# Layer norm and offsets of layer 1 by halves, window positions in parts of two and six tiles

**Profiler page.** How to read it: one execution, slowest core, us unless ns; L and a number is a source line. 1 busy time by engine, 2 the same in 40 slices (tenths; PEclk the granted TensorE clock), 3 DMA queues, 4 the chain that set the end, 5 groups by cost and what they waited for, 6 DMA issues and landing times.

```text
span 686.3 us, 11929 instructions
## 1 busy us (share of the span) xinstructions
PE 584.1 (85%) x4295; PEld 443.6 (65%) x4295; DVE 519.9 (76%) x881; ACT 400.0 (58%) x660; POOL 348.3 (51%) x274
## 2 busy tenths in 40 slices
PE   5659999999999689999962667878756899999997
PEld 3436777778887557777741444555535678888885
DVE  5987999777877675777787197898885877777776
ACT  2606555665777456777733587675732556666663
POOL 0758667777888342233102078798891623333300
PEclk9978999999999679999986556575655799999999
DMA  9901000000000600000611510000100000000001
GB/s 328 305 9 32 1 0 1 1 0 1 1 0 1 245 1 0 1 1 0 194 52 12 36 39 25 27 26 25 37 13 5 0 1 0 1 1 0 1 1 31
DMA packets 37346, 25.07 MB, mean 37 GB/s; under 512 B 21428, under 2 KB 29792, under 8 KB 36772
## 3 DMA queue, kind: packets, MB, share of 16 engines
q1 hardware_dynamic: 37140, 23.54, 12.4%
q10 hardware_dynamic: 144, 0.72, 0.3%
HBM read 22.86 MB, written 1.40 MB: 35 GB/s over the span
## 4 chain that ended last, share of the span: by engine, by line
PE 73%; DVE 13%; ACT 7%; issue 3%; DMA 2%; POOL 1%; SPq 0%; DVEq 0%; ACTq 0%; POOLq 0%
PE ps L1410 17%; PE ps L1411 17%; PE ps L1412 17%; DVE mx L900 4%; PE ps L1708 3%; PE ps L1738 3%; PE ps L1438 2%; PE ps L1685 2%; ACT hat L763 2%; ACT attT L794 2%; PE ps L1749 2%; PE ps L1502 1%; PE ps L1393 1%; PE ps L1584 1%; PE ps L1585 1%
## 5 line engine op out<-in xcount | busy, mean ns | idle before, releaser
L526 POOL TENSOR_TENSOR pTl<-pT,pTh 128x512 fp32r<-128x512 f32 (+1 forms) x102 | 130.2, 1292 | 38.0 <-ACT pTh L670 35.3
L1081 DVE TENSOR_TENSOR hl<-ps,hh 128x512 fp32r<-128x512 f32 x128 | 86.2, 685 | 31.3 <-ACT hh L711 30.6
L669 ACT ACTIVATE pT<-ps 128x512 f32<-128x512 f32 (+1 forms) x102 | 61.2, 600 | 60.2 <-DVE ps L965 54.6
L464 POOL CAST wh<-w 128x512 fp32r<-128x512 f32 x32 | 19.3, 613 | 136.4 <-PE ps L1412 136.4
L1410 PE MATMUL ps<-lnTl,wh 128*128 128x512 f32 x192 | 77.9, 406 | 2.0 <-POOL wl L454 1.0
L1411 PE MATMUL ps<-lnTh,wl 128*128 128x512 f32 x192 | 77.2, 402 | 0.0
L1412 PE MATMUL ps<-lnTh,wh 128*128 128x512 f32 x192 | 77.1, 402 | 0.0
L827 ACT ACTIVATE sg<-ps,late 128x512 f32<-128x512 f32 x64 | 44.2, 690 | 49.0 <-PE ps L1412 48.9
L939 DVE TENSOR_TENSOR ps<-ps,pT 128x512 f32<-128x512 f32 x100 | 69.1, 691 | 2.7 <-ACT pT L669 0.7
L1377 DVE SCALAR_TENSOR_TENSOR ps<-ps,late,sg 128x512 f32<-128x512 f32 x64 | 48.3, 756 | 28.9 <-ACT sg L827 28.9
L711 ACT CAST hh<-ps 128x512 fp32r<-128x512 f32 x112 | 65.4, 584 | 4.9 <-DVE ps L1377 4.9
(11 more groups left out here) (213 smaller groups left out, 1358.0 us busy)
## 6 DMA issues: line engine op xcount, KB each, us to landing
w<-in_w SPq DMA_DIRECT2D x3, 2048.0 KB, 8.7
ctxT<-in_ctxT SPq DMA_DIRECT2D x3, 1024.0 KB, 10.2
vwin<-window_values SPq DMA_DIRECT2D x16, 192.0 KB, 2.9
late<-in_late SPq DMA_DIRECT2D x1, 1048.5 KB, 13.3
early<-in_early ACTq DMA_DIRECT2D x1, 705.5 KB, 6.5
xres<-in_x SPq DMA_DIRECT2D x1, 512.0 KB, 5.9
window_values<-vst SPq DMA_DIRECT2D x1, 512.0 KB
out_x<-xres SPq DMA_DIRECT2D x2, 256.0 KB, 2.4
```

Of the source, the lines that this page charges most:

```text
L526: pool.tensor_tensor(pTl[0:n, j % NPB, :], pT[0:n, j % NPB, :], pTh[0:n, j % NPB, :].bitcast(F32), ALU.subtract).then_inc(s_pl, 1)
L669: act.activation(pT[0:n, j % NPB, :], ps[0:n, score_bank(j), :], ACT.Exp).then_inc(s_p, 1)
L1081: dve.tensor_tensor(hl[:, n % 2, c, :], raw, hh[:, n % 2, c, :].bitcast(F32), ALU.subtract).then_inc(s_hl, 1)
```

**Starting point.**

| | us |
|---|---|
| median of 3 runs | 687.83 (687.34 to 690.44) |
| profiled execution, its own time | 688.47 |
| its span | 686.3 |
| start of the first residual add of layer 0's experts | 353.51 |
| flag computed (VectorE, line 1353) | 390.95 |
| first product of the loop on GpSimd (line 564) | 398.15 |

**Computes.**

```python
x = x + _L0_ffn_ref(_layernorm(x), ...)
# _L1_xattn_ref(ctx, ctx, _layernorm(x), ...): H = 16 heads, NK = 5 samples
Qp = jnp.einsum('bqd,ed->bqe', q, Wq) + bq
off = jnp.einsum('bqd,ed->bqe', Qp, Woff) + boff
loc_x = jnp.mod(ref + off + loc, sign_lens[:, None, None, None])
xg = loc_x / (key_len - 1) * 2.0 - 1.0
ix = ((xg + 1.0) * key_len - 1.0) / 2.0
x0 = jnp.floor(ix); dx = ix - x0
sk = 0.5 * ((1 - dx) * Kh[x0] + dx * Kh[x0 + 1])      # the same for sv
attn = softmax(einsum('bhqd,bhqkd->bhqk', Qh / sqrt(HD), sk))
ctx = einsum('bhqk,bhqkd->bhqd', attn, sv)
return ctx @ Wo.T + bo
```

**Modification.** The layer norm ahead of layer 1's attention is computed half by half, and so are its turning, the queries and the offsets. The positions are computed in a part of two tiles and a part of six. Of the first part SyncE stores and loads two of the four groups of heads and ScalarE's queue the other two; all of the second part is on SyncE. `xb` has a semaphore for each part in place of one for each quarter. TensorE does the scores of the first batch and the count ahead of the first turn; the distances, the turn and the hat of the second batch move behind the branch on the flag.

```diff
+PART = [(0, 2), (2, TT)]
...
-        s_ok, s_okn, s_flag, s_xst, s_xb = sem("ok"), sem("okn"), sem("flag"), sem("xst"), [sem(f"xb{k}") for k in range(4)]
+        s_ok, s_okn, s_flag, s_xst, s_xb = sem("ok"), sem("okn"), sem("flag"), [sem("xst0"), sem("xst1")], [sem("xb0"), sem("xb1")]
...
+        def store_positions(eng, k, groups):
+
+            a, b = PART[k]
+            eng.wait_ge(s_pos, k + 1)
+            for c in groups:
+                eng.dma_start(xpos[c].rearrange("(i p) r -> p i r", p=P)[:, a:b, :],
+                              xq[:, a:b, c * HG * NK:(c + 1) * HG * NK]).then_inc(s_xst[k], 16)
+
+        def load_positions(eng, k, groups):
+
+            a, b = (i * P // QB for i in PART[k])
+            eng.wait_ge(s_xst[k], 16 * CG)
+            for c in groups:
+                eng.dma_start(xb[c * P // CG:(c + 1) * P // CG, a:b, :],
+                              bass.AP(xpos.tensor, (c * T + a * QB) * HG * NK,
+                                      [[NK, P // CG], [QB * HG * NK, b - a], [1, NK]])).then_inc(s_xb[k], 16)
...
+            store_positions(sp, 0, range(CG // 2))
+            load_positions(sp, 0, range(CG // 2))
+            store_positions(sp, 1, range(CG))
+            load_positions(sp, 1, range(CG))
...
-                pool.wait_ge(s_xb[k], 16 * CG)
+                pool.wait_ge(s_xb[min(k, 1)], 16 * CG)
...
-            split_positions(1)
             pool.wait_ge(s_flag, 1)
             near = pool.value_load(flag[0:1, 0:1], min_val=0, max_val=1)
             with pool.If(near == 1):
+                split_positions(1)
...
-            def layernorm(n):
-                act.wait_ge(s_var, n + 1)
-                act.activation(sd[:], mv[:, :, 1], ACT.Sqrt).then_inc(s_sd, 1)
-
-            def turned(n):
-                for h in range(NH):
+            def layernorm(n, at=0, tiles=slice(0, TT)):
+                act.wait_ge(s_var, VARS[n] + at + 1)
+                act.activation(sd[:, tiles], mv[:, tiles, 1], ACT.Sqrt).then_inc(s_sd, 1)
+
+            def turned(n, halves=range(NH)):
...
-            layernorm(2)
-            turned(2)
             for h in range(NH):
+                layernorm(2, h, slice(NTH * h, NTH * (h + 1)))
+            for h in range(NH):
+                turned(2, [h])
...
+            store_positions(act, 0, range(CG // 2, CG))
+            queries(0, range(HG - 1))
+            load_positions(act, 0, range(CG // 2, CG))
+            queries(0, [HG - 1])
             turned_positions(0)
             distances(0)
             hats(0)
-            distances(1)
-            turned_positions(1)
-            hats(1)
             act.wait_ge(s_flag, 1)
             near = act.value_load(flag[0:1, 0:1], min_val=0, max_val=1)
             with act.If(near == 1):
+                distances(1)
+                turned_positions(1)
+                hats(1)
...
+            def half_moments(h):
+
+                tiles = range(NTH * h, NTH * (h + 1))
+                link(statistics(xres, tiles))
+                for i in tiles:
+                    last = dve.bn_aggr(mv[:, i, :], stats[:, i, :])
+                link(last)
+                ts = slice(NTH * h, NTH * (h + 1))
+                dve.tensor_scalar(mv[:, ts, 1], mv[:, ts, 1], EPS, None, ALU.add).then_inc(s_var, 1)
+
+            def half_normalised(n, h):
+
+                ts = slice(NTH * h, NTH * (h + 1))
+                dve.wait_ge(s_sd, VARS[n] + h + 1)
+                link(dve.reciprocal(rstd[:, ts], sd[:, ts]))
+                for i in range(NTH * h, NTH * (h + 1)):
+                    dve.tensor_scalar(xn[:, i, :], xres[:, i, :], mv[:, i, 0:1], rstd[:, i:i + 1], ALU.subtract,
+                                      ALU.mult).then_inc(s_xn, 1)
...
+            add_experts(0, 0)
+            dve.wait_ge(s_x, 1)
+            half_moments(0)
+            add_experts(0, 1)
+            half_normalised(2, 0)
+            dve.wait_ge(s_x, 2)
+            half_moments(1)
+            half_normalised(2, 1)
...
+            def positions(k):
+
+                first, end = PART[k]
+                ts, n = slice(first, end), end - first
+                ht, ha, hy, hc, hr, hv = (ap[:, first * HK:end * HK] for ap in pos)
...
+                for h in range(first // NTH, -(-end // NTH)):
+                    a, b = max(first, NTH * h), min(end, NTH * (h + 1))
+                    dve.wait_ge(s_off, h + 1)
+                    link(dve.tensor_tensor(tiles(ht)[:, a - first:b - first, :],
+                                           ps[:, h, (a - NTH * h) * HK:(b - NTH * h) * HK].rearrange("p (i j) -> p i j", j=HK),
+                                           la("boff").unsqueeze(1).to_broadcast([P, b - a, HK]), ALU.add))
...
-            turn(2)
             for h in range(NH):
+                tiles = range(NTH * h, NTH * (h + 1))
+                turn(2, tiles)
                 pe.wait_ge(s_lnT, 2 * NH + h + 1)
                 pe.matmul(ps[:, 2 + h, :], la("wqT"), lnT[:, h * HALF:(h + 1) * HALF], start=True, stop=True).then_inc(s_qp, 1)
-            for i in range(TT):
-                pe.wait_ge(s_qps, i // 4 + 1)
-                last = pe.matmul(ps[:, i // 4, (i % 4) * HK:(i % 4 + 1) * HK], qpT[:, i * P:(i + 1) * P], la("woffT"),
-                                 start=True, stop=True)
-                if i % 4 == 3:
-                    last.then_inc(s_off, 1)
+                pe.wait_ge(s_qps, h + 1)
+                for i in tiles:
+                    last = pe.matmul(ps[:, h, (i % 4) * HK:(i % 4 + 1) * HK], qpT[:, i * P:(i + 1) * P], la("woffT"),
+                                     start=True, stop=True)
+                last.then_inc(s_off, 1)
...
-                    pe.wait_ge(s_pos, g + 1)
+                    pe.wait_ge(s_pos, len(PART))
...
+            scores(0)
+            for k in range(len(PART)):
+                pe.wait_ge(s_ok, k + 1)
+                last = pe.matmul(ps[0:1, 7, 0:1], okc[:, k:k + 1], ea("one"), start=(k == 0), stop=(k == len(PART) - 1))
+            last.then_inc(s_okn, 1)
             turn_positions(0)
-            scores(0)
             distances(0)
-            distances(1)
-            turn_positions(1)
-            for h in range(NH):
-                pe.wait_ge(s_ok, h + 1)
-                last = pe.matmul(ps[0:1, 7, 0:1], okc[:, h:h + 1], ea("one"), start=(h == 0), stop=(h == NH - 1))
-            last.then_inc(s_okn, 1)
             pe.wait_ge(s_flag, 1)
             near = pe.value_load(flag[0:1, 0:1], min_val=0, max_val=1)
             with pe.If(near == 1):
...
                                              attT[:, g % 2, b, cs], start=True, stop=True)
                     last.then_inc(s_av, 1)
 
+                distances(1)
+                turn_positions(1)
                 scores(1)
```

More of the change, by code:

```diff
@@ L180, in xattn_ffn_kernel @@
         ctxoT = sb("ctxoT", [P, T])
-        okc = sb("okc", [P, NH])
+        okc = sb("okc", [P, len(PART)])
         with ExitStack() as near:
@@ L306, in xattn_ffn_kernel @@
         GATE_BANK = [4, 6]
+        VARS = [0, 1, 2, 4]
         MATS = [[(w1_0, 0), (w2_0, 2)], [(w1_1, 0), (w2_1, 1), (w3_1, 2)]]
@@ L393, in _ @@
             sp.dma_start(w3_1[:], w3_1_in.rearrange("e (c p) d -> p e c d", p=P)).then_inc(in_w1[2], 16)
-            n = NBLK // 4
-            for h in range(NH):
[L397 to L407, removed]
+            store_positions(sp, 0, range(CG // 2))
+            load_positions(sp, 0, range(CG // 2))
+            store_positions(sp, 1, range(CG))
+            load_positions(sp, 1, range(CG))
             sp.wait_ge(s_flag, 1)
@@ L420, in _ @@
                 sp.wait_ge(s_qb, HG)
-                sp.wait_ge(s_hat, 2)
-                for k in range(4):
+                sp.wait_ge(s_hat, 1)
+                sp.wait_ge(s_picks, 1)
+                for k in range(2):
                     sp.wait_ge(s_xb[k], 16 * CG)
@@ L554, in _ @@
             with pool.If(near == 1):
+                split_positions(1)
                 for g in range(NBATCH):
                     if g == 0:
-                        pool.wait_ge(s_xst, 16 * NH * CG)
+                        for k in range(2):
+                            pool.wait_ge(s_xst[k], 16 * CG)
                     if g in (1, 2):
@@ L591, in _ @@
             act.dma_start(early[:], early_in).then_inc(in_early, 16)
-            def layernorm(n):
-                act.wait_ge(s_var, n + 1)
-                act.activation(sd[:], mv[:, :, 1], ACT.Sqrt).then_inc(s_sd, 1)
-            def turned(n):
-                for h in range(NH):
+            def layernorm(n, at=0, tiles=slice(0, TT)):
+                act.wait_ge(s_var, VARS[n] + at + 1)
+                act.activation(sd[:, tiles], mv[:, tiles, 1], ACT.Sqrt).then_inc(s_sd, 1)
+            def turned(n, halves=range(NH)):
+                for h in halves:
                     act.wait_ge(s_xnT, NH * n + h + 1)
@@ L778, in _ @@
             act.wait_ge(s_qps, NH)
-            queries(0, range(HG))
```

(54 more changed lines are left out.)

**Effect.** New time over old: 1.0047, so close to no change.

The changed kernel takes 691.45 us, median of 19 runs (690.31 to 696.16); the kernel before, measured beside it, 688.22 us (687.15 to 693.20). The ratio is 1.0047, with a 95% interval from 1.0032 to 1.0062: slower by about 3.2 us. The time lies above the predicted range, which ended at 689.6 us. By its ratio the change is still within the half per cent to which the prediction gave 0.72; "slower by over 0.5%" had been given one in ten. The profiled execution took 691.45 us, its span is 689.6 us.

What follows compares the result with a forecast made beforehand. The prediction held the kernel latency-bound where the change acts, by a serial chain up to the loop's first GpSimd product. 1 us lost at the second xrow and 1.8 us gained after it net about 0.8 us: 687.0 us, range 684.4 to 689.6.

Steps and rivals of the forecast that it cites:

- slower by over 0.5%: Outcome for the whole kernel's time, given 0.10, beside 0.72 within 0.5% and 0.18 faster by over 0.5%.
- the start of the first GpSimd product: Sixteen-batch loop: what counts is how much earlier than 398.15 us its GpSimd product starts; net gain about 0.8 us.
- the early first part and the early flag: Ahead of the loop: first quarter of xb near 375.5 instead of 379.3 us, flag some 12 us earlier; loop cannot use this.
- from the copy of the second `xrow` to the first product: Last stretch before the loop's GpSimd product: 5.6 us instead of 7.4, a gain of 1.8 us.
- the six-tile positions: Second part, ahead of its loads: positions done near 374 us, their stores land near 381 us.
- The load of the six-tile part: Load into xb after the stores: twelve old 20 KB pieces at a similar rate, landing near 389.5 us.
- The end of the six-tile positions: Second part's positions chain, before its stores: done near 374 us.
- a gain of 1 us at the first offsets: Start of the stage, ahead of the positions: first offsets ready about 1 us earlier.
- the strongest way to the other side: Six-tile load well below the old rate, landing near 394 us: everything 3.5 to 4 us later, time 691.5 us.
- the steps behind the load: From load landing near 389.5 us to second xrow near 391.6 us, then 5.6 us to the GpSimd product.
- The first hat: Ahead of the loop, after the first quarter of xb: comes 4 us earlier.

Runs made afterwards that it cites:

- both undone: Changed kernel with layer norm, turning, queries and offsets whole as before, and the second quarter loaded separately with its own semaphore: 685.23 us, ratio 0.9943 to the kernel before.

**Why the prediction was wrong.**

**The main cause.** The changed kernel is 0.47% slower, 3.2 us, because the second quarter of the positions (256 tokens of `xb`) was put into the six-tile part and waits for the transfers of all six tiles, while TensorE and ScalarE have its turn and its copy ahead of the second hat, the second scores and the first exponential. That is their program order: the first two batches don't read this quarter, but they stand behind it. GpSimd sat idle for 16.29 us before it and VectorE for 9.27 us until the first exponential was done. The quarter lands at 393.84 us, 10.4 us after its loads are first issued. With nothing changed but that its 256 tokens are loaded first, by 20 KB transfers with a semaphore of their own, it lands 4.6 us after the first issue, the loop starts 5.1 us earlier and the time is 0.9981 of the kernel before instead of 1.0047. With equal parts of four tiles, and all else as changed, the second quarter comes with the first part and the time is 0.9992. Either undoing removes the loss.

**The account.** By the distance from the first residual add to the first product of the loop, the change is three steps, each the difference of two kernels that ran, so that they add up by themselves. Two queues, the small first part and the early flag, with layer norm whole and the second quarter by itself: 44.64 to 41.26 us, a gain of 3.38, which no run splits further. The layer norm and queries by halves: 41.26 to 43.12, a loss of 1.86. The load as one piece: 43.12 to 48.23, a loss of 5.11 (with the layer norm whole it is 46.67 - 41.26 = 5.41). The sum is a loss of 3.59 us.

**What was right.** That what counts is the start of the first GpSimd product. That the early first part and the early flag do not by themselves start the loop sooner, since its start hangs on the second quarter. That from the copy of the second `xrow` to the first product only 5.6 us are needed instead of 7.4, because flag and first product are long done: it was 401.69 - 396.02 = 5.67 us. And that the six-tile positions need some 7 us from the end of the computation to the end of the store: it was 6.6.

**What was wrong: two terms of the sum.** The product was predicted at 397.2 us and came at 401.69.

- The load of the six-tile part. The prediction took twelve of the old 20 KB pieces at the old issue rate and put the landing 8.5 us after the stores (381 to 389.5). It took 10.4 us (383.45 to 393.84), 1.9 more. The four large transfers were issued in 5.51 us, but the last of them took 6.76 us from issue to landing instead of 3.06, with the DMA engines busy for 0.7 or more of nearly all that time. The bytes themselves came at about the rate forecast: the last packet of 20 bytes (one row of five positions) ended at 391.77 us, 8.3 us after the stores. The completion came 2.07 us after that packet, where it was 1.04 us for the first part's load and 0.45 us for the last load ahead of the loop in the kernel before. In these 2 us the loads of the value windows, which the early flag lets start sooner, were on the same engines (their first packet is at 391.43 us); whether they held up the last completions no run shows. A landing near 394 us and a time of 691.5 had been named as the strongest way to the other side, through one large load well below the old rate. Both figures came true, the rate of the packets did not fall so far, and the case had no chance of its own beside the one in ten for "slower by over 0.5%".
- The end of the six-tile positions. It was put near 374 us and came at 376.82, 2.8 later. The prediction gave the halves a gain of 1 us at the first offsets, which would have been at 363.3 us. They came at 364.55: the first offsets stand 11.09 us after the first residual add, before 10.80. And it gave them no cost, although the second half now goes through turn, copy, queries, copy and offsets behind the first: VectorE waited 1.69 us for the second offsets. These two, 1.2 and 1.7 us, make up the 2.8 to within 0.1. With the layer norm whole the positions are done 1.87 us sooner after the residual add, and take 375.62 - 365.01 = 10.61 us from the first offsets on, close to the 10.7 that the prediction had left for them.

The store was 0.4 us shorter than predicted, and the steps behind the load 0.2 us longer: 1.9 + 2.8 - 0.4 + 0.2 = 4.5 us.

One more step missed without an effect on the time. The first hat was to come 4 us earlier; it came 1.36 us earlier (its last operation started at 384.83 us, before at 386.19). GpSimd had split the first quarter by 377.61 us, but TensorE turned it only at 379.68: the change puts the count ahead of that turn, and the count needs the positions of all six tiles of the second part.

The Trainium skill, page "DMA: Bandwidth & Descriptors", section "Rules for kernel authors", advises for many small transfers to coalesce them into one large one. The runs here agree with it on throughput at most: cut in two, the same bytes took longer to issue (7.75 us instead of 5.51), but what the loop waits for came 5 us sooner. For the time until the first needed piece is there, the measurement decides against it. The same page of the Trainium skill says under "Issuing engines are not separate DMA queues" that transfers from several engines end on the same 16 DMA engines and that only issue time is saved. The trace agrees as far as it goes: two queues issued the first part's stores in 0.88 and 0.91 us, where one had taken 2.02 us for its four, but with parts of four tiles the last of the two-queue loads still took 6.5 us to land.

**What stays open.** How much of a head start survives the loop. With the layer norm whole the loop began 1.6 us sooner and the time did not show it. The loop, first to last product, took 112.42 us in the kernel before, 112.19 with the change and 112.23 with parts of four and four, each at a granted clock of 0.64 from 400 to 520 us; it took 113.31 with the second quarter by itself (0.60), 113.71 with the layer norm whole (0.62) and 114.64 with both undone (0.61). The longer loops go with the lower clocks, but that is one profile each, and no run held the clock fixed. Open too is what a later turn of the second quarter would give: if it stood where the fifth batch needs it, the loop's start would not hang on this load at all.

**What to carry to other kernels.**

When a transfer is cut into parts, put the cut where the consumer's first need ends, and give that piece its own semaphore and the head of the queue: what gates the next stage must not wait for bytes that it does not read. Ask also whether the stage reads the piece or only stands behind it in an engine's program; here the first batches only stood behind it. Before making a first part smaller, ask which piece gates the stage behind it; here it was the second quarter, and shrinking the first only pushed it back. Splitting a chain in halves can cost where the second half's result is the one that gates: here it brought the first offsets no earlier and the end of the positions 1.87 us later.

**What the runs showed of the hardware.**

- Loads of rows of 20 bytes (five positions) are slow for their bytes. The six-tile loads move 240 KB in 12,288 such rows, and landed 10.4 us after the first issue at rates of 18 to 46 GB/s from 385 us until the window loads join them at 391, with the DMA engines busy for 0.7 or more. The line of DMA share and GB/s of the changed kernel, 360 to 400 us in slices of 1 us:

```profile
DMA  0000000013200990027073005989979799930000
GB/s 0 0 0 0 0 0 0 0 20 40 21 0 1 38 42 1 0 41 91 6 85 39 0 0 19 43 32 32 44 18 46 75 195 145 143 36 7 16 0 0
```

- The 192 KB window loads, with rows of 512 bytes, come behind them on the same queue, and the stretch with them reaches 195 GB/s at the same share. And issuing grew with size: three of the 20 KB loads took 0.32, 0.57 and 0.56 us in the queue, the 60 KB loads 0.32, 1.44 and 1.75.
- TensorE, by the granted clock, ran the halved queries at the lower of its two levels, 1.2 GHz: the granted clock was 0.50 from 358 to 371 us, where the kernel before had 0.62 and then 0.88. With short pieces and waits between them (in 358 to 364 us TensorE was busy for 3.59 us, before for 5.62), the two matmuls of one half took 2.08 us, while all four had taken 2.94 us in the kernel before. With the layer norm whole the clock was 0.55 and then 0.95, and the four took 3.07 us.
